# Placing the three later convolution taps of a chunk back to back on VectorE in a conditioned Mamba block

## What was changed

The positions of the three later taps of a chunk are set 0.02 apart instead of 0.7. They were at 0.9, 1.6 and 2.3 positions behind the eviction; they are at 0.22, 0.24 and 0.26. The bank's `free` follows the last tap and so is 2.04 positions earlier, and the stages that share the banks are placed by it. The first batch's own taps are not touched.

```diff
             put(pos + lag, reader, kind, j, b)
             if kind == "in":
                 for delay in range(1, TAPS):
-                    free[no] = pos + lag + 0.2 + 0.7 * delay
+                    free[no] = pos + lag + 0.2 + 0.02 * delay
                     put(free[no], "dve", "tap", j, b, delay)
             elif kind == "o":
                 put(pos + lag + 0.5, "sp", "o", j, b)
```

## What the kernel has to compute

```python
ada = silu(c) @ ada_w.T + ada_b;  shift, scale, gate = split(ada, 3)
xn = layernorm(x, ln_g, ln_b) * (1 + scale) + shift
x_in, z = split(xn @ in_proj_w.T, 2)                      # 4 x 512 x 512 each
u = silu(conv1d(x_in, conv_w, 4 taps, causal, per channel) + conv_b)
dt_r, B, C = split(u @ x_proj_w.T, [64, 80])
dt = softplus(dt_r @ dt_proj_w.T + dt_proj_b);  A = -exp(A_log)
h[t] = h[t-1] * exp(dt[t] * A) + dt[t] * u[t] * B[t]      # 512 channels x 16 states
y[t] = sum over states of h[t] * C[t]
out = x + gate * ((y + u * D_param) * silu(z)) @ out_proj_w.T
```

## Baseline

| | before |
|---|---|
| time, median of 3 runs | 439.92 us (439.04 to 440.05) |
| profiled execution, its own time | 439.47 us |
| its span | 437.6 us |
| TensorE matmul busy | 417.5 us (95%) |
| VectorE busy | 360.5 us (82%) |
| GpSimd busy | 340.4 us (78%) |
| ScalarE busy | 297.4 us (68%) |
| granted TensorE clock, mean | 0.996 |

### One profiled run, no edit

The page is one execution under the profiler, slowest core; times in us unless marked ns, Lnnn a source line. Parts: engine busy times, 40 slices in busy tenths (PEclk is TensorE's granted clock), DMA queues, the critical chain, the costliest instruction groups (busy, mean ns, idle before and its releaser), DMA issues.

```text
span 437.6 us, 8976 instructions
## 1 busy us (share of the span) xinstructions
PE 417.5 (95%) x3604; PEld 305.6 (70%) x3604; DVE 360.5 (82%) x385; ACT 297.4 (68%) x425; POOL 340.4 (78%) x176
## 2 busy tenths in 40 slices
PE   8998799879999999999999999999999999999995
PEld 5545576657777767667777766667877777788774
DVE  3469778998786889898886889898877898899974
ACT  3459978596897654596888754487896677467520
POOL 2014976889799976789899986679889998799970
PEclk9999899999999999999999999999999999999999
DMA  7509610000266700020255700020245800010001
GB/s 265 203 3 334 244 49 0 1 2 5 17 208 196 211 1 18 9 73 3 9 172 185 220 0 1 25 72 1 8 117 197 264 3 25 25 49 2 1 0 49
DMA packets 29177, 35.80 MB, mean 82 GB/s; under 512 B 15184, under 2 KB 18000, under 8 KB 29136
## 3 DMA queue, kind: packets, MB, share of 16 engines
q1 hardware_dynamic: 29136, 35.23, 25.9%
HBM read 30.80 MB, written 4.42 MB: 80 GB/s over the span
## 4 chain that ended last, share of the span: by engine, by line
PE 82%; DVE 7%; ACT 5%; issue 4%; POOL 1%; DVEq 0%; POOLq 0%; ACTq 0%
PE dbu_ps L716 27%; PE y_ps L734 25%; PE work_ps L675 5%; PE work_ps L637 5%; DVE h L971 4%; PE work_ps L633 4%; PE work_ps L642 4%; DVE u L934 2%; PE work_ps L658 2%; PE work_ps L666 2%; PE work_ps L583 1%; PE work_ps L670 1%; POOL prod L554 1%; PE work_ps L626 1%; ACT d_a L872 1%
## 5 line engine op out<-in xcount | busy, mean ns | idle before, releaser
L554 POOL TENSOR_TENSOR prod<-h,c_rep 128x1024 f32<-128x1024 f32 x127 | 299.0, 2370 | 57.4 <-DVE h L971 55.6
L971 DVE TENSOR_TENSOR_SCAN h<-d_a,dbu_ps 128x512 f32<-128x512 f32 x256 | 296.6, 1205 | 48.0 <-PE dbu_ps L716 44.8
L872 ACT ACTIVATE d_a<-dt,a_neg 128x512 f32<-128x512 f32 x256 | 175.9, 718 | 59.1 <-DVE h L971 58.6
L716 PEld LDWEIGHTS dbu_ps<-diag,dtu_rows 64*128 64x128 f32 x2048 | 125.8, 188 | 58.6 <-issue 38.3
L716 PE MATMUL dbu_ps<-diag,dtu_rows 64*128 64x128 f32 x2048 | 149.0, 285 | 6.7 <-DVE h L971 5.6
L734 PE MATMUL y_ps<-ident,prod 128*128 128x128 f32 x1024 | 138.3, 279 | 0.0
L734 PEld LDWEIGHTS y_ps<-ident,prod 128*128 128x128 f32 x1024 | 112.7, 142 | 23.7 <-issue 12.1
L675 PE MATMUL work_ps<-yg_cols,w_out 128*128 128x512 f32 x64 | 33.0, 602 | 2.0 <-ACT yg_cols L854 2.0
L637 PE MATMUL work_ps<-w_z,xn 128*128 128x512 f32 x60 | 30.9, 605 | 0.7 <-ACT dt L840 0.7
L934 DVE SCALAR_TENSOR_TENSOR u<-work_ps,vec,u 128x511 f32<-128x511 f32 (+2 forms) x36 | 26.5, 737 | 5.9 <-ACT u L821 5.6
L633 PE MATMUL work_ps<-xn,w_x 128*128 128x512 f32 x48 | 25.5, 612 | 0.8 <-DVE u L934 0.8
(11 more groups left out here) (103 smaller groups left out, 264.1 us busy)
## 6 DMA issues: line engine op xcount, KB each, us to landing
c_rep<-c_dram SPq DMA_DIRECT2D x32, 512.0 KB, 4.7
diag<-diag_dram SPq DMA_DIRECT2D x48, 128.0 KB, 3.8
x_sb<-in_x_rows SPq DMA_DIRECT2D x4, 512.0 KB, 3.7
xt_sb<-in_x_cols SPq DMA_DIRECT2D x4, 512.0 KB, 3.4
diag_dram<-diag SPq DMA_DIRECT2D x16, 128.0 KB, 7.5
out_cols<-xt_sb SPq DMA_DIRECT2D x8, 256.0 KB, 2.0
diag<-in_ada_w SPq DMA_DIRECT2D x3, 512.0 KB, 6.9
w_x<-in_in_x_w SPq DMA_DIRECT2D x1, 512.0 KB, 7.3
```

What stands on the lines that cost most here:

```text
L554: nc.gpsimd.tensor_tensor(prod[:, g % RP].rearrange("p n t -> p (n t)"), h[:, g % RH].rearrange("p n t -> p (n t)"), c_rep[:, j, :], ALU.m ...
L716: op = nc.tensor.matmul(bank[:, k * P:(k + 1) * P], lhsT=rows[lane, k, :], rhs=diag[lane, (b * SETS + j) % RS, k].rearrange("p t n -> p (t ...
L872: nc.scalar.activation(d_a[:, i % RA, :], dt[:, q % RT, :], ACT.Exp, scale=a_neg[:, a_col:a_col + 1]).then_inc(da_ready, 1)
L971: nc.vector.tensor_tensor_scan(h[:, g % RH, n, :], d_a[:, i % RA, :], dbu, 0.0, ALU.mult, ALU.add).then_inc(scan_done, 1)
```

## On the chip

New time over old: 1.0443, so slower.

| | before | after |
|---|---|---|
| time, median | 439.76 us (439.04 to 440.05, 4 runs) | 459.08 us (458.13 to 459.37, 4 runs) |
| profiled execution, its own time | 439.47 us | 459.37 us |
| its span | 437.6 us | 457.6 us |
| TensorE busy | 417.5 us | 423.5 us |
| TensorE idle (span less busy) | 20.1 us | 34.1 us |

The change makes the kernel slower, by a ratio of 1.0443 (95% interval 1.0429 to 1.0457), 19.3 us. The two spans differ by 20.0 us. Of these, 14.0 us are idle time of TensorE and 6.0 us are matmuls that took longer. VectorE's work is the same within 1.6 us. Batches are counted from 0, and a batch's taps are worked while the batch before it is scanned, so the changed taps are those of batches 1, 2 and 3, four chunks each.

What follows compares the result with a forecast made beforehand. TensorE was taken to bound the kernel (95% busy), VectorE almost as full, each held by the other. Per batch 4.3 us lost less about 2 back, 4.6 for two, plus 0.5 for batch 1: +5, 445 us, 80% range 439.5 to 451.5.

Steps and rivals of the forecast that it cites:

- VectorE would stall ahead of tap one: First chunk of batch 2: VectorE stalls 1.5 us for the eviction, three taps take 2.2 us, TensorE stops about 2.2 us.
- batch 1 costs 0.5 us: Batch 1's changed taps: with longer lags there, the loss was put at about 0.5 us.
- the gross number: Batches 2 and 3, four chunks each: 2.2 us for the first, about 0.7 for each other, 4.3 us a batch.
- the refund: Batches 2 and 3: later DVE waits and the 0.4 us a bank waited for its taps, about 2 us given back.
- The rival way: Banks free about 2 positions earlier, input projections move ahead, taps cost no stall: 438 us; chance of faster 0.14.
- the sum: Whole kernel: 2.3 us a batch, 4.6 for batches 2 and 3, about 0.5 for batch 1: +5 us.

## Review

### Why the prediction was wrong: right way, right mechanism where it was worked out, four times too small

The main cause, outright: the change puts the first tap directly behind the eviction's place, ahead of a scan that used to run while TensorE's projection and ScalarE's eviction were still on their way. VectorE takes its work in program order, so it stands still in front of the tap with runnable scans behind it, and then runs all three taps before them. Its idle time ahead of the taps rose from 5.9 to 27.1 us, TensorE's idle time for late scans from 5.6 to 20.5 us. (A set below is 16 matmuls of TensorE, the input of two scans; it may start when the scans of the set two earlier have ended. A burst is a chunk's three taps in a row. The changed taps are those of batches 1, 2 and 3, counted from 0.) With the same bursts two scans later the waits ahead of the taps fell to 1.0 us and the kernel took 440.98 us against 439.70 before, where the change takes 459.08.

That order is a property of the engine too: "The DVE's queue is one in-order queue" (the Trainium skill, DVE: scalar operands, raw-bit mode, write accounting and state across instructions, section 5). By that rule a scan whose input is there can't pass a waiting tap, and the trace agrees, with 4.00 us of standing in batch 1 while the set that the next scans read was complete.

Point by point:

- *That VectorE would stall ahead of tap one, run three taps and hold the next set back:* right. For the first chunk of batch 2 the prediction had a stall of 1.5 us, 2.2 us of taps and a stop of TensorE of 2.2 us; the trace after has 1.47, 2.32 and 2.32 us.
- *That batch 1 costs 0.5 us, for its longer lags between matmul and eviction:* this is the step that failed. With the change in batch 1 alone the kernel lost 11.2 us, over half of it all. In the traces before and after, 10.8 us more lie between the set ahead of batch 1's first tap and the first tap of batch 2: about 6.5 us of waits for scans, and 4.2 us by which TensorE was busier. The lag is a distance in positions, not in time. In batch 1 the last matmuls of a projection stand on TensorE directly behind a set, VectorE had used up every scan ahead of the tap, and it waited 2.99, 4.00, 2.52 and 2.10 us for the four chunks, 11.6 us in all, where batch 2 had 8.1 (1.47, 3.69, 1.47 and 1.46). The 0.5 was worked out from no row of the profile.
- *That batches 2 and 3 lose 4.3 us each and get 2 us back:* the gross number was right, the refund was not. The first lines of batch 3's taps, before and after the change:

```profile
253.93 0.75 DVE L934 SCALAR_TENSOR_TENSOR u<-work_ps,vec,u 128x511 f32<-128x511 f32 x1 [0.35 <-ACT u L821]
...
270.32 2.32 DVE L934 SCALAR_TENSOR_TENSOR u<-work_ps,vec,u 128x511 f32<-128x511 f32 x3 [1.47 <-ACT u L821]
```

They are 16.39 us apart and those of batch 2 11.24 us, so batch 2 lost 5.15 us, and the remaining 3.6 us of the spans' 20.0 came behind: 8.8 us for both, where 4.6 was forecast. In each of the two, TensorE's waits for scans grew by 4.2 us (from 0.9 to 5.1), 2.3 of them at the first chunk, and only about 0.5 us came back. The rest is the clock: TensorE was 1.5 us busier in batch 2, and no busier in batch 3.
- *The rival way, to a faster kernel, that banks free earlier would pull the projections ahead and cover the wait:* the projections moved and it did not matter. With the taps as in the change and the banks' positions as before, the kernel took 458.8 us.
- *What the sum did not have:* the two delays do not add. The first tap early alone cost 7.0 us, the burst alone 3.0 us, both together 19.6 us. The traces show a ring: late scans hold back the next set on TensorE, the next projection stands behind that set, its eviction comes later, and the next tap waits again. With the taps apart, a scan runs between them and feeds the ring. In batch 1 the waits ahead of tap one were 11.6 us with both, and 5.9 us with the first tap early alone. The traces say how the part that is there only with both divides. Counted from the set ahead of the first changed tap, the profiled execution grew by 19.3 us with both (banks as before), by 2.2 with the burst alone and by 6.5 with the first tap early alone, and TensorE was busier by 6.7, 1.4 and 0.5 us. Of the 10.6 us that only both together cost there, 4.8 are a busier TensorE and 5.8 its idle time. The ring itself is read from the traces; no run cut it at one link only, so it is not shown that it makes all of the idle part.
- *TensorE's clock:* not in the sum either. A stop of TensorE costs more than its length where the clock falls behind it. The windows of the kernel after (columns: start and end, length, then busy us and count of TensorE, weight loads, VectorE, ScalarE and GpSimd, then the granted clock, DMA share, GB/s) show it for three stretches, each right behind a stop of TensorE for scans, of 4.66, 2.32 and 2.33 us:

```profile
78.60:82.30 3.70, 3.69 (x19) 2.35 (x20) 2.18 (x2) 1.44 (x2) 3.66 (x2) 0.54 0.00 0
167.50:171.20 3.70, 3.65 (x25) 3.46 (x26) 3.70 (x4) 2.00 (x3) 3.21 (x2) 0.54 0.01 2
273.90:277.00 3.10, 3.09 (x28) 2.45 (x29) 3.10 (x4) 1.96 (x3) 2.65 (x2) 1.00 0.00 0
```

In the first two the granted clock is 0.54, almost all of the stretch at the lower of its two levels (1.2 GHz rather than 2.4), and a set took 1.90 and 2.08 us, not 1.16. Over the whole kernel TensorE was busy 6.0 us longer for the same instructions, 4.2 of them in batch 1; the other 14.0 us of the span are idle time, and the waits for scans alone grew by 14.9. The Trainium skill (TensorE: Matmul & The Clock Gate, Part 1) puts this down to a gate that passes half of the clock's pulses after the array has been idle; by that rule the stretch behind a stop is the slow one, and the trace agrees in the first two stretches and not in the third.

### What to carry to other kernels

On an engine that works in program order, look first at where the first instruction of a group that depends on another engine stands, and then at how tightly the group is packed (here the packing alone cost 3.0 us, the early first tap 7.0, both 19.6): put enough work that is ready ahead of it to cover the way from the other engine (two scans of 1.2 us each left 1.3 us of the 19.6), and do not take that cover from a distance in a schedule's own units, but from the waits in the trace. Read each stage that the change touches: the one whose price was not worked out from its rows held over half of the loss. Where two engines wait for one another through a shallow buffer, price two delays together, since both can cost far more than the sum of each alone (here 19.6 us against 10.0).

### What the runs showed of the hardware that was not expected

- The same stop of TensorE need not have the same price. Behind a stop of 2.32 us in batch 2 the clock fell (0.54 over the next 3.7 us, the set 2.08 us long), and behind one of 2.33 us at the same place of batch 3 it stayed at 1.00 (the set 1.16 us). With the burst alone it fell behind a stop of 2.72 us.
- Three taps in a row, each of which reads what the one before wrote, left almost no gap: 2.32 us from the first start to the last end, of which the taps are three times 0.75. Scans in a row even overlap in the trace: four took 4.54 us, where one alone takes 1.21.
